# Node rows turned to columns on VectorE and through memory instead of on TensorE, in a graph network kernel

**Profiler page.** One profiled execution on the slowest core, in us unless ns is written; L12 is line 12 of the kernel. 1 busy time (PEld: TensorE's weight loads), 2 busy tenths in 40 slices (PEclk: granted clock), 3 DMA queues, 4 the chain that ended last, 5 costly groups with the idle time before them and its releaser, 6 DMA issues.

```text
span 3182.7 us, 54601 instructions
## 1 busy us (share of the span) xinstructions
PE 3089.4 (97%) x14711; PEld 2565.2 (81%) x14711; DVE 2006.4 (63%) x4460; ACT 2137.4 (67%) x3830; POOL 1459.9 (46%) x1294
## 2 busy tenths in 40 slices
PE   2899999999999999999999999999999999998998
PEld 2788888888888888888888888888888888886997
DVE  4556666666666666666666666666666666656887
ACT  3677777777777777777777777777777777663443
POOL 4334444444444444444444444444444444325776
PEclk9999999999999999999999999999999999998999
DMA  4134433443334433443334433344334333338886
GB/s 142 48 89 118 120 101 105 118 121 115 98 110 121 121 104 103 115 121 116 101 106 121 121 106 106 111 121 120 98 105 121 112 106 89 92 85 255 268 259 195
DMA packets 389767, 388.77 MB, mean 122 GB/s; under 512 B 31434, under 2 KB 283360, under 8 KB 389690
## 3 DMA queue, kind: packets, MB, share of 16 engines
q1 hardware_dynamic: 346020, 305.43, 32.0%
q0 software_dynamic: 39200, 76.39, 9.3%
q10 hardware_dynamic: 4470, 6.10, 0.6%
HBM read 189.31 MB, written 199.20 MB: 122 GB/s over the span
## 4 chain that ended last, share of the span: by engine, by line
PE 90%; issue 3%; DMA 3%; POOL 2%; DVE 1%; ACT 0%; ACTq 0%; DVEq 0%; POOLq 0%; SPq 0%
PE bank L1397 34%; PE bank L1385 33%; PE bank L1327 10%; PE bank L1406 8%; PE bank L1369 1%; PE bank L1414 1%; POOL out L449 1%; DMA out<-x_res,out_all 1%; DMA z_out<-z_table,from_all 1%; PE bank L595 1%; POOL z_out L434 1%; PE bank L585 0%; PE bank L1355 0%; DMA agg_table<-e_sum,rep_all 0%; DVE h L547 0%
## 5 line engine op out<-in xcount | busy, mean ns | idle before, releaser
L845 POOL TENSOR_TENSOR h_lo<-h,h_hi 128x512 fp32r<-128x512 f32 x392 | 506.2, 1291 | 1498.1 <-ACT h_hi L991 1498.1
L1385 PE MATMUL bank<-a_hi,w_lo 128*128 128x512 f32 x1568 | 617.5, 394 | 0.0
L1385 PE MATMUL bank<-a_hi,w_hi 128*128 128x512 f32 x1568 | 616.5, 393 | 0.7 <-DVE h L1246 0.7
L1397 PE MATMUL bank<-h_hi,w_lo 128*128 128x512 f32 x1568 | 616.6, 393 | 0.0
L1397 PE MATMUL bank<-h_hi,w_hi 128*128 128x512 f32 x1568 | 614.3, 392 | 0.0
L1385 PE MATMUL bank<-a_lo,w_hi 128*128 128x512 f32 x1568 | 613.0, 391 | 0.0
L1397 PE MATMUL bank<-h_lo,w_hi 128*128 128x512 f32 x1568 | 611.8, 390 | 0.0
L986 ACT ACTIVATE ex<-ex 128x512 f32<-128x512 f32 x392 | 247.8, 632 | 334.5 <-DVE ex L1239 334.5
L991 ACT ACTIVATE h_hi<-h 128x512 fp32r<-128x512 f32 x392 | 247.9, 632 | 299.1 <-DVE h L1246 299.1
L1239 DVE TENSOR_SCALAR ex<-bank 128x512 f32<-128x512 f32 x392 | 270.6, 690 | 214.6 <-ACT bank L981 214.3
L1246 DVE SCALAR_TENSOR_TENSOR h<-ex,bank 128x512 f32<-128x512 f32 x392 | 269.3, 687 | 207.0 <-ACT ex L986 206.2
(11 more groups left out here) (168 smaller groups left out, 5610.8 us busy)
## 6 DMA issues: line engine op xcount, KB each, us to landing
z_table<-z_out SPq DMA_DIRECT2D x390, 256.0 KB
own_table<-own SPq DMA_DIRECT2D x96, 320.0 KB, 5.0
x_in<-in_x SPq DMA_DIRECT2D x98, 256.0 KB, 5.8
agg_in<-agg_table SPq DMA_DIRECT2D x98, 256.0 KB, 3.5
x_res<-in_x SPq DMA_DIRECT2D x98, 256.0 KB, 4.3
out<-x_res SPq DMA_DIRECT2D x98, 256.0 KB, 2.1
z_out<-own_table SPq DMA_DIRECT2D x98, 256.0 KB
agg_table<-zeros SPq DMA_DIRECT2D x88, 256.0 KB
```

Source lines behind the costliest of these rows:

```text
L845: pool.tensor_tensor(h2_lo[:, q, c, :], h2[:, c % 2, :], h2_hi[:, q, c, :].bitcast(F32), ALU.subtract)\
L1385: last = pe.matmul(Y[c % 2][:, :], W[2][a][:, k * H + c * P:k * H + (c + 1) * P], A1[b][:, q, k, :], start=(k == 0 and m == 0), stop=(k == ...
L1397: last = pe.matmul(ZB(n, c)[:, :], W[3][a][:, k * H + c * P:k * H + (c + 1) * P], H2[b][:, q, k, :], start=(k == 0 and m == 0), stop=(k == ...
```

**Starting point.**

- median of 3 runs: 3184.55 us (3183.82 to 3185.09)
- profiled execution: 3184.53 us, span 3182.7 us
- granted TensorE clock, mean: 0.994 of full speed
- TensorE (PE) busy: 3089.4 us, 97%
- VectorE (DVE) busy: 2006.4 us, 63%
- ScalarE (ACT) busy: 2137.4 us, 67%
- GpSimd (POOL) busy: 1459.9 us, 46%
- chain that ended last: PE 90%, issue 3%, DMA 3%, POOL 2%
- hardware DMA queue of the loop (q1): 305.43 MB, 32.0% of 16 engines' span
- transposes of the node rows (L1369): 392, mean 277 ns
- time the trace lists in front of L1369 for GpSimd's sum: 1.9 us, once

**Task.**

```python
def agg(v):                                    # v + sum over edges of the source rows
    return v + segment_sum(v[src], dst, num_segments=50000)

h  = maximum(layernorm(x), 0)                  # (50000, 128)
h  = agg(h)
h  = maximum(h @ w1 + b1, 0) @ w2 + b2         # 128 -> 512 -> 512
h  = elu(h)
h2 = agg(h)
out = x + (maximum(h2 @ w3 + b3, 0) @ w4 + b4) # 512 -> 512 -> 128
```

**Change tried.** TensorE's transposes of the node rows are gone. VectorE turns the tile within 32 by 32 blocks into `h0` in the second quarter; four DMAs store the blocks to a table in memory with the block rows exchanged; one DMA loads the tile, now with a feature on each partition and its columns in another order, to `hT`; ScalarE and VectorE read it from there in the fourth quarter and put the columns back in order as they write the two parts. The waits that guarded HB and `h0` follow. On GpSimd the gathers of a step now stand ahead of the last of the four low parts.

```diff
+        def permuted(columns):
+            return columns.rearrange("p (a j c) -> p j a c", a=4, j=SUB)
+        def by_row(columns):
+            return columns.rearrange("p (j a c) -> p j a c", a=4, j=SUB)
...
             def load_agg(n, q):
-                wait(sp, hT_ps, n - 1)
+                wait(sp, h_flipped, n - 1)
...
+            def store_h(n, q):
+                wait(sp, hT_lo_ready, n)
+                sp.wait_ge(h_flipped, n + 1)
+                apart(sp)
+                wait(sp, hT_loaded[q], filled(n, q) - 16)
+                rows = hT_table[q * P:(q + 1) * P, :].rearrange("(b i) c -> i b c", b=4)
+                for a in range(4):
+                    sp.dma_start(rows[:, :, a * P:(a + 1) * P],
+                                 h0[a * Q:(a + 1) * Q, q, :].rearrange("i (b c) -> i b c", b=4))\
+                      .then_inc(hT_stored[q], 16)
+
+            def load_hT(n, q):
+                sp.wait_ge(hT_stored[q], 4 * filled(n, q))
+                sp.dma_start(hT[:, :], hT_table[q * P:(q + 1) * P, :]).then_inc(hT_loaded[q], 16)
...
                 if exists(i + 3):
                     load_agg(i + 3, 1 - q)
+                if exists(i + 2):
+                    store_h(i + 2, q)
+                    load_hT(i + 2, q)
                 if exists(i - 2):
                     store_out(i - 2, q)
...
                     low_h2(i, 2, q)
-                    low_h2(i, 3, q)
                 if edges and E0 < o + 1 < TE2:
                     gather(o + 1, q)
...
                     own_gather(e, 1 - q, min((z_last + 1) * ROWS, N))
+                if exists(i):
+                    low_h2(i, 3, q)
...
             def norm(n, q, half):
                 act.wait_ge(nmr_ready, n + 1)
-                wait(act, h1_ready, n - 1)
+                wait(act, hT_stored[q], 4 * filled(n, q) - 64)
...
             def upper_hT(n, q):
-                act.wait_ge(hT_ps, n + 1)
+                act.wait_ge(hT_loaded[q], filled(n, q))
                 wait(act, l1_ps, KC * (n - 1))
-                act.activation(hT_hi[:, q, :], HB[:, :], ACT.Copy).then_inc(hT_hi_ready, 1)
+                act.activation(by_row(hT_hi[:, q, :]), permuted(hT[:, :]), ACT.Copy).then_inc(hT_hi_ready, 1)
...
-                    if c == 2:
-                        if exists(i + 2):
-                            upper_hT(i + 2, q)
+                    if c == 3 and exists(i + 2):
+                        upper_hT(i + 2, q)
...
+            def flip_h(n, q):
+                dve.wait_ge(h1_ready, n + 1)
+                dve.transpose(h0[:, q, :].rearrange("p (b j a) -> p b j a", b=4, j=SUB),
+                              agg_in[:, q, :].rearrange("p (j b a) -> p b j a", b=4, j=SUB)).then_inc(h_flipped, 1)
+
             def low_hT(n, q):
                 dve.wait_ge(hT_hi_ready, n + 1)
-                dve.tensor_tensor(hT_lo[:, q, :], HB[:, :], hT_hi[:, q, :].bitcast(F32), ALU.subtract)\
+                dve.tensor_tensor(by_row(hT_lo[:, q, :]), permuted(hT[:, :]), by_row(hT_hi[:, q, :].bitcast(F32)),
+                                  ALU.subtract)\
                    .then_inc(hT_lo_ready, 1)
...
                     if c == 1:
                         edge_part(dve, general_case, edge_stats, o, 1 - q)
+                        if exists(i + 2):
+                            flip_h(i + 2, q)
...
-                    if c == 2 and exists(i + 2):
+                    if c == 3 and exists(i + 2):
                         low_hT(i + 2, q)
...
-            def transpose_in(n, q):
-                pe.wait_ge(h1_ready, n + 1)
-                wait(pe, out_ready, n - 4)
-                edge = min(n + E0, TE2 - 1) if isinstance(n, int) else n + E0
-                pe.wait_ge(e_sum_ready, edge + 1)
-                for j in range(SUB):
-                    last = pe.transpose(HB[:, j * P:(j + 1) * P], agg_in[:, q, j * D:(j + 1) * D], ident[:, :])
-                last.then_inc(hT_ps, 1)
...
-            def transpose_out(n, last_hT):
+            def transpose_out(n):
                 pe.wait_ge(oT_ready, n + 1)
-                pe.wait_ge(hT_lo_ready, last_hT)
+                pe.wait_ge(e_sum_ready, min(n + E0 + 5, TE2) if isinstance(n, int) else n + E0 + 5)
...
-                    if c == 1 and exists(i + 2):
-                        transpose_in(i + 2, q)
```

More of the change, by code:

```diff
@@ L55, in gnn_kernel @@
     key_rows = nc.dram_tensor("key_rows", [TE4 * P], F32).ap()
+    hT_table = nc.dram_tensor("hT_table", [2 * P, ROWS], F32).ap()
     win_rows = nc.dram_tensor("win_rows", [TE4 * P], F32).ap()
@@ L85, in gnn_kernel @@
         h0 = sb("h0", [P, 2, SUB * D])
+        hT = sb("hT", [P, ROWS])
         hT_hi = sb("hT_hi", [P, 2, ROWS], F32R)
@@ L199, in gnn_kernel @@
         h0_ready, h1_ready = sem("h0_ready"), sem("h1_ready")
-        hT_ps, hT_hi_ready, hT_lo_ready = sem("hT_ps"), sem("hT_hi_ready"), sem("hT_lo_ready")
+        h_flipped, hT_hi_ready, hT_lo_ready = sem("h_flipped"), sem("hT_hi_ready"), sem("hT_lo_ready")
+        hT_stored = [sem(f"hT_stored{q}") for q in range(2)]
+        hT_loaded = [sem(f"hT_loaded{q}") for q in range(2)]
         l1_ps, r1_ready, a1_hi_ready, a1_lo_ready = sem("l1_ps"), sem("r1_ready"), sem("a1_hi_ready"), sem("a1_lo_ready")
@@ L824, in late_gather @@
                 if j >= 2 and part == "x":
-                    pool.wait_ge(hT_ps, T)
+                    for n in (T - 2, T - 1):
+                        pool.wait_ge(hT_stored[n % 2], 4 * filled(n, n % 2))
+                    pool.wait_ge(h_flipped, T)
                 rows, table = (late_own[j][:, 0:H], z_table) if part == "z" else (late_own[j][:, H:W], x)
@@ L1435, in step @@
                         layer4(n, k)
-                    if c == 1 and exists(i + 2):
-                        transpose_in(i + 2, q)
                     if c == 2 and exists(i - 2):
-                        transpose_out(i - 2, i + 3 if exists(i + 2) else T)
+                        transpose_out(i - 2)
                     if c == 3:
@@ L1447, in _ @@
             layer4(T - 2, 3)
-            transpose_out(T - 2, T)
+            transpose_out(T - 2)
             for k in range(KC):
                 layer4(T - 1, k)
-            transpose_out(T - 1, T)
+            transpose_out(T - 1)
             tail_pe(pe, product)
```

**Estimate beforehand.** TensorE, busy in 97% of the span, was taken to bound the kernel. 3184.5 - 44 (transposes gone) + 6 (start) gave about 3147 us; the prediction was 3146 us, between 3136 and 3166.

**Effect.** Change in run time: -1.2%.

The changed kernel takes 3146.55 us (median of 4 runs, 3144.29 to 3147.72) against 3184.41 us: 37.9 us less, a ratio of 0.988 with a 95% interval of 0.9863 to 0.9897. The profiled execution took 3146.8 us.

What follows compares the result with a forecast made beforehand.

Steps and rivals of the forecast that it cites:

- The main cause: TensorE's queue, second quarter: without a tile's four transposes the next matmuls start 0.45 us sooner; 98 tiles make 44 us.
- How the price was read: TensorE's timeline: start of the second matmul behind the transposes, 1515.67 against about 1515.22; 0.45 us, below their 0.60 us record.
- The one-time cost at the start: Start of the kernel, where nothing covers the memory trip: an estimate of 6 us, paid once.
- the forecast's own terms for the trip: From VectorE's flip to hT: stores issued in 3.9 us, 2 to 3 us to land, then a load of 3.5 us.
- the margin of the way through memory: Fourth quarter: hT lands at about 1521, ScalarE wants it at about 1523.5; about 2 us to spare.
- the strongest adverse case of the forecast: Trip lands so late that ScalarE holds TensorE 1 us in each tile: about 3238 us; chance of slower 0.09.
- VectorE's added work: One block transpose a tile on VectorE, 63% busy: 0.71 us each, 70 us in all, off the path.
- The gathers: On GpSimd, moved ahead: they fill an idle gap and bring its sum forward by about 3.6 us.

**Why the prediction was right, and which of its sizes were off.**

The forecast was 3146 us, and the median is 3146.55 us.

**The main cause held: TensorE's queue.** The forecast said that TensorE bounds the loop, that four transposes cost 0.45 us there per tile, and that 98 tiles make 44 us. From the first to the last of TensorE's transposes of the output, which both kernels keep, the loop became 43.3 us shorter. With four spare transposes of a constant put back at the old place, and everything else as changed, this stretch took 2742.5 us, the very length of before, and the kernel 3192.26 us. So the slots in TensorE's queue are the whole gain in the loop; neither the bank that the transposes of the node rows no longer fill nor the order of the other engines adds to it. The mean granted TensorE clock was 0.994 of full speed in both profiles, so it has no part in the difference.

**How the price was read held, and it was a little low.** The records of the transposes add up to 60.1 us over the run, and the timeline shows 0.60 us for four. The price is what they put between their neighbours: the second matmul behind them starts 0.91 us after the last layer 4 matmul with them, 0.46 us without, which is the 0.45 us of the forecast. A whole steady step became 0.47 us shorter (28.61 to 28.14 us). On the other hand only 93 of the 98 tiles were transposed between the first and the last output transposes; the first five, from 59 to 142 us in the kernel before, come ahead of them. 93 x 0.47 = 43.7 us, and the last two steps, which had none, took 0.6 us more: that is the 43.3 us within rounding. So one transpose costs 0.47 / 4 = 0.12 us in this queue, while its record is 277 ns long in the mean: it is the starts that decide. The Trainium skill, "TensorE: Matmul & The Clock Gate", Part 4, gives about 275 ns for one 128 by 128 bf16 transpose in a kernel. The records here, of f32, are of that length.

**The one-time cost at the start held, in part by luck.** It was put at 6 us without a sum, while the forecast's own terms for the trip (3.9 us to issue the stores, 2 to 3 to land, 3.5 for the load) make 9.4 to 10.4 us. Without the store and the load (and so without the exchange of block rows across partitions) the first output transposes came 6.3 us sooner and the kernel took 3138.93 us. Against the kernel before, the changed one starts its first output transposes 4.8 us later, and the tail behind its last ones is 0.9 us longer: -43.3 + 4.8 + 0.9 = -37.6, the difference of the spans. The forecast's -44 + 6 = -38 is closer to it than its terms were: the price per tile was a little low, five of the 98 tiles lie outside the loop, and the 6 us had no sum behind them.

**Off: the margin of the way through memory.** The forecast put the landing about 2 us ahead of ScalarE's reading; the trace shows 7.5 us. Counted from the first layer 1 matmul of the step, the tile was to land at 19.8 us and to be read at 22.3 us; it landed at 15.8 and was read at 23.3. Two terms make 3.0 of the 4.0 us of the landing. The four stores were given 3.9 us to issue, after the four stores of layer 3's output; but those move 256 KB each and these 64 KB each, and took 1.76 us. The load was given 3.5 us and lands after 2.6 us. So the strongest adverse case of the forecast, a trip so late that TensorE waits 1 us in each tile and the kernel takes 3238 us, was further off than it looked. The Trainium skill, "DMA: Bandwidth & Descriptors", Anatomy of one DMA, has a fixed part of about 2.0 us for a DMA on GpSimd's path plus bytes over 436 GB/s; an estimate from that page gives 2.15 us for 64 KB and 2.6 us for 256 KB. These DMAs come from SyncE's queue, and their 2.3 and 2.6 us lie close to it; other DMAs of 256 KB on the same queue land after 2.1 to 4.5 us (medians), so here the time of a transfer is not set by its bytes alone.

**Off: VectorE's added work.** It was given as 70 us; VectorE's busy time grew by 144 us. The transpose is 69 us of it, at 0.70 us each as forecast. Another 93 us came from an operation of 128 x 4 elements that the change does not touch (last section). The two make 162 us of records; VectorE's records overlap a little where one follows another, and the busy time counts such stretches once, so it grew by less. The forecast had seen that GpSimd's sum would start about 3.6 us sooner (it starts 3.8 us sooner in its step), but not that it would then meet this operation. It cost no time, because VectorE had room: the loop is the same length with and without it.

**The gathers had no part in the loop.** With GpSimd's gathers put back behind the last of its four low parts, first to last took 2699.0 us against 2699.2, and the kernel 3149.32 us.

**What to carry to other kernels.**

On an engine whose queue has no gap, price an operation by the distance between the starts of its neighbours, with it and without it, and not by the length of its record; on the others, what counts is whether the result is there when the next engine asks. A round trip through memory of some 8 us (here from VectorE's flip at 1491.63 to the landing at 1499.6) can then be cheaper than 0.47 us of the bound engine, if it starts well ahead of its use; here TensorE took up the tile 20 us after the flip, and the price was paid once, where the pipeline fills. When reading a DMA's issue and landing from another DMA, compare the bytes of each part first, and do not take them to settle it: of two 256 KB loads in one step here, one took 0.33 us to issue and the other 1.16.

**What had not been expected of the hardware.**

A small VectorE operation waited for the whole of a GpSimd operation that ran beside it. VectorE adds a constant to 128 x 4 variances, from SBUF to SBUF. Its line before (durations in ns: least, median, most):

```profile
L1216 DVE TENSOR_SCALAR mv<-mv x98: 169/171/1029, 50.3 to 2761.1; 128x4 f32<-128x4 f32 x98
```

The same line in the changed kernel, with one instance and GpSimd's sum beside it in the timeline:

```profile
L1250 DVE TENSOR_SCALAR mv<-mv x98: 169/1272/1291, 49.8 to 2722.9; 128x4 f32<-128x4 f32 x98
...
1513.31 1.30 POOL L873 TENSOR_TENSOR agg_in<-agg_in,h 128x512 f32<-128x512 f32 x1
...
1513.34 1.29 DVE L1250 TENSOR_SCALAR mv<-mv 128x4 f32<-128x4 f32 x1
```

And with the gathers put back, which moves the sum away from it:

```profile
L1249 DVE TENSOR_SCALAR mv<-mv x98: 170/171/1029, 49.6 to 2725.0; 128x4 f32<-128x4 f32 x98
```

The median is 171, 1272 and 171 ns. In the instance shown, VectorE's record starts 0.03 us after GpSimd's and both end within 0.02 us of each other: four elements per partition last as long as GpSimd's 512. In the changed kernel 94 of the 98 instances run beside the sum, start up to 0.7 us after it and end 0.02 to 0.03 us after it.

Not every small operation waits. In the same step another one, on one element per partition, starts in the middle of a GpSimd operation of the same kind and takes its usual time; 91 of its 98 instances start so, and the longest takes 0.16 us:

```profile
1519.24 1.29 POOL L878 TENSOR_TENSOR h_lo<-h,h_hi 128x512 fp32r<-128x512 f32 x1 [4.63 <-ACT h_hi L1025]
...
1519.87 0.15 DVE L1205 TENSOR_SCALAR e_mv<-e_mv 128x1 f32<-128x1 f32 x1
```

The Trainium skill, "SBUF — State Buffer", SBUF: two separate sides, says that GpSimd and a VectorE operation in a performance mode that uses two ports, or with two inputs in SBUF, share one pair of ports as an exclusive lock that is held for a whole instruction, and that the one that starts second is blocked until the first is done. The rows of the slow operation agree; that it runs in such a mode and the other does not, no run here shows. By the profile it is VectorE's busy time that grew, so a higher busy share may be waiting and not work.
